# Keys of a strided attention sorted by remainder modulo 4, with new orders of steps

### What does this kernel compute?

```python
STRIDES = [1, 1, 2, 2, 2, 2, 4, 4, 4, 4, 8, 8, 8, 8, 16, 16]

def hepos_attention(x, Wqkv, bqkv, Wout, bout):
    qkv = x @ Wqkv + bqkv
    q, k, v = jnp.split(qkv, 3, axis=-1)
    ...
    for h, stride in enumerate(STRIDES):
        k_s = k[:, h, ::stride, :]
        v_s = v[:, h, ::stride, :]
        scores = jnp.einsum('bqd,bkd->bqk', q[:, h], k_s) * scale
        attn = jax.nn.softmax(scores, axis=-1)
        outs.append(jnp.einsum('bqk,bkd->bqd', attn, v_s))
    out = jnp.stack(outs, axis=1)
    out = out.transpose(0, 2, 1, 3).reshape(B, L, D)
    return out @ Wout + bout

x = x + 0.5 * _L0_ffn_ref(_layernorm(x, axis=-1), ...)    # A
x = x + _L0_attn_ref(_layernorm(x, axis=-1), ...)         # B
x = x + 0.5 * _L0_ffn_ref(_layernorm(x, axis=-1), ...)    # C
x = x + 0.5 * _L1_ffn_ref(_layernorm(x, axis=-1), ...)    # D
x = x + _L1_attn_ref(_layernorm(x, axis=-1), ...)         # E, with its wide network E2
x = x + 0.5 * _L1_ffn_ref(_layernorm(x, axis=-1), ...)    # F
```

### Which lines change?

In stage E the copy into XT now sorts the tokens by their remainder modulo 4: the 128 tokens with remainder 0 come first, then those with remainder 1, 2 and 3. The key products of the heads with strides 1, 2 and 4 and all their value products then read neighbouring columns; strides 8 and 16 read every second and every fourth. The queries come out in the sorted order too, and the copy into AO puts the sums back in the order of the tokens. The softmax and the sums over the keys are as they were. The four ORDER tables are replaced by new ones with the same steps (119 lines of them differ; a few of TensorE's are shown).

```diff
--- before.py
+++ after.py
@@ -40,120 +40,119 @@
 ORDER_PE = """
...
-0:xt.E.0 0:xt.E.1 0:content.E.1 1:xt.C.1 0:content.E.0 1:xt.C.0 1:h1.C.0.0 1:gc.C.0 1:h1.C.0.1
...
-1:tf.C.0.0 0:part.E.0 0:exp.E.3.0 0:shift.E.2 1:h1.C.1.1 1:h1.C.1.0 1:h2.C.1.1 0:part.E.1 1:h2.C.1.0 1:h3.C.1.1
-0:max.E.1.0 1:h3.C.1.0 1:tf.C.1.1 0:max.E.1.1 1:tf.C.1.0 1:h1.C.2.1 0:shift.E.1 1:h2.C.2.1 0:max.E.0.0 1:h3.C.2.1
...
+0:mout.D.1 1:proj.B.0 1:proj.B.1 0:xt.E.0 0:xt.E.1 0:content.E.1 1:xt.C.0 0:content.E.0 1:xt.C.1 1:h1.C.0.0 1:h1.C.0.1
...
+0:max.E.2.0 1:h1.C.1.0 1:h1.C.1.1 1:h2.C.1.0 1:h2.C.1.1 1:h3.C.1.0 1:h3.C.1.1 0:shift.E.2 1:tf.C.1.0 0:exp.E.3.0
+0:part.E.0 0:max.E.1.0 1:tf.C.1.1 0:part.E.1 0:max.E.1.1 0:v.E 1:h1.C.2.1 0:max.E.0.0 0:shift.E.1 1:h2.C.2.1
...
@@ -179,9 +178,11 @@
 
 def tile_of_keys(columns, stride, t):
 
+    n = columns.shape[1] // 4
     if stride > 4:
-        return columns[:, ::stride]
-    return columns[:, (0, 2, 1, 3)[t]::4]
+        return columns[:, 0:n:stride // 4]
+    own = (0, 2, 1, 3)[t]
+    return columns[:, n * own:n * own + n]
 
 
 def exp_rounds(s, g, T):
@@ -726,9 +727,9 @@
                                 parts = [(dst, XT[:, q, f, :])]
                             elif m == 0:
                                 parts = [(dst.rearrange("p (a b c) -> p a b c", a=2, b=2),
-                                          XT[:, q, f, :].rearrange("p (c b a) -> p a b c", a=2, b=2))]
+                                          XT[:, q, f, :].rearrange("p (b a c) -> p a b c", a=2, b=2))]
                             else:
-                                parts = [(dst[:, at:at + T // step], XT[:, q, f, 0:T:step])
+                                parts = [(dst[:, at:at + T // step], XT[:, q, f, 0:P:step // 4])
                                          for at, step in ((0, 4), (P, 8), (P + 64, 16))]
                             for n, (own, x) in enumerate(parts):
                                 last = mm(own, weights, x, f == 0 and n == 0, f == KT - 1)
@@ -1218,7 +1219,11 @@
 
                     src = when_full(act, "xt", s, q, h).rearrange("p (f n) -> p f n", f=KT)
                     dst = XT[:, q, :, tokens(h)]
-                    if s in ("B", "D", "E", "F"):
+                    if s == "E":
+                        n = HALF // 4
+                        own = XT[:, q].rearrange("p f (r c) -> p f c r", r=4)[:, :, n * h:n * h + n]
+                        last = act.activation(own, src.rearrange("p f (c r) -> p f c r", r=4), ACT.Copy)
+                    if s in ("B", "D", "F"):
                         last = act.activation(dst, src, ACT.Copy)
                     for f in range(KT):
                         if s in "AC":
@@ -1331,7 +1336,10 @@
                     before = before_in(added, (s, q, g))
                     if before:
                         when_full(act, "divide", *before)
-                    freed(act.activation(AO[:, q, :], src, ACT.Copy), "sum", s, q, g)
+                    dst = AO[:, q, :]
+                    if s == "E":
+                        dst, src = dst.rearrange("p (c r) -> p c r", r=4), src.rearrange("p (r c) -> p c r", r=4)
+                    freed(act.activation(dst, src, ACT.Copy), "sum", s, q, g)
 
                 def attended(s, q, h):
```

More of the change, by code:

```diff
@@ L42 @@
 ORDER_PE = """
[L43 to L67, removed]
@@ L68 @@
-1:tf.C.0.0 0:part.E.0 0:exp.E.3.0 0:shift.E.2 1:h1.C.1.1 1:h1.C.1.0 1:h2.C.1.1 0:part.E.1 1:h2.C.1.0 1:h3.C.1.1
-0:max.E.1.0 1:h3.C.1.0 1:tf.C.1.1 0:max.E.1.1 1:tf.C.1.0 1:h1.C.2.1 0:shift.E.1 1:h2.C.2.1 0:max.E.0.0 1:h3.C.2.1
-1:h1.C.2.0 1:tf.C.2.1 0:max.E.0.1 1:h2.C.2.0 1:h3.C.2.0 0:v.E 0:max.E.0.2 1:tf.C.2.0 0:exp.E.2.0 1:back.C.1
-0:sum.E.3.0 1:back.C.0 0:sum.E.2.0 0:max.E.0.3 1:xt.D.1 0:divide.E.3 0:exp.E.1.0 1:inner.D.1 0:shift.E.0 1:xt.D.0
-1:inner.D.0 0:exp.E.1.1 1:relu.D.0.1 1:relu.D.1.0 0:sum.E.1.0 1:relu.D.1.3 1:relu.D.0.2 1:relu.D.1.2 0:exp.E.0.0
@@ L73 @@
[L73 to L82, removed]
@@ L83 @@
-1:relu.F.1.0 1:xt.F.0 1:relu.F.0.0 1:xt.F.1 1:relu.F.1.1 1:inner.F.0 1:inner.F.1 1:relu.F.0.3 1:mout.F.0 1:relu.F.1.2
-1:relu.F.1.3 1:mout.F.1
+0:xt.A.1 0:xt.A.0 0:h1.A.0.1 0:gc.A.0 0:h1.A.0.0 0:h2.A.0.1 0:gc.A.1 0:gc.A.2 0:h3.A.0.1 0:h2.A.0.0 0:h3.A.0.0
+0:tf.A.0.1 1:xt.A.1 0:tf.A.0.0 0:h1.A.1.1 0:h1.A.1.0 0:h2.A.1.1 0:h2.A.1.0 0:h3.A.1.1 1:xt.A.0 0:tf.A.1.1 0:h3.A.1.0
+0:tf.A.1.0 0:h1.A.2.1 0:h2.A.2.1 0:h1.A.2.0 0:h2.A.2.0 0:h3.A.2.0 1:gc.A.0 0:h3.A.2.1 0:tf.A.2.1 0:tf.A.2.0 1:gc.A.1
+0:back.A.0 0:back.A.1 1:h1.A.0.0 1:gc.A.2 1:h2.A.0.0 1:h3.A.0.0 1:h1.A.0.1 1:h2.A.0.1 0:xt.B.1 0:xt.B.0 0:latent.B
@@ new lines @@
+1:tf.A.0.0 1:h3.A.0.1 0:kvt.B 0:content.B.0 0:turn.B.0.k 1:tf.A.0.1 0:turn.B.0.q 0:turn.B.1.k 0:turn.B.1.q
+0:content.B.1 0:v.B 1:h1.A.1.1 1:h2.A.1.1 1:h1.A.1.0 0:max.B.0.0 1:h2.A.1.0 1:h3.A.1.1 0:max.B.0.1 1:tf.A.1.1
+1:h3.A.1.0 0:max.B.0.2 1:tf.A.1.0 0:shift.B.0 0:turn.B.2.k 0:exp.B.0.0 0:exp.B.0.1 1:h1.A.2.1 0:turn.B.2.q 0:max.B.1.0
+1:h2.A.2.1 1:h1.A.2.0 0:max.B.1.1 1:h3.A.2.1 1:h2.A.2.0 1:tf.A.2.1 1:h3.A.2.0 0:max.B.1.2 0:sum.B.0.0 0:sum.B.0.1
+0:shift.B.1 1:tf.A.2.0 0:exp.B.0.2 1:back.A.1 0:turn.B.3.k 0:exp.B.1.0 0:sum.B.0.2 1:back.A.0 0:exp.B.1.1 0:turn.B.3.q
@@ new lines @@
+0:max.B.2.0 0:sum.B.1.0 0:exp.B.1.2 1:xt.B.0 0:max.B.2.1 0:sum.B.1.1 0:divide.B.0 0:max.B.2.2 0:sum.B.1.2 0:shift.B.2
+1:xt.B.1 0:divide.B.1 0:exp.B.2.0 1:latent.B 0:sum.B.2.0 0:exp.B.2.1 0:exp.B.2.2 1:kvt.B 0:max.B.3.0 1:turn.B.0.q
+0:sum.B.2.1 0:sum.B.2.2 0:max.B.3.1 0:divide.B.2 1:content.B.0 0:max.B.3.2 1:turn.B.0.k 0:shift.B.3 1:turn.B.1.k 1:v.B
+0:exp.B.3.0 0:exp.B.3.1 0:exp.B.3.2 0:sum.B.3.0 0:sum.B.3.1 1:turn.B.1.q 0:sum.B.3.2 0:divide.B.3 0:att.B.1
+1:max.B.0.0 0:proj.B.1 0:att.B.0 1:max.B.0.1 1:content.B.1 1:max.B.0.2 0:proj.B.0 1:shift.B.0 1:turn.B.2.k 1:exp.B.0.0
@@ new lines @@
+0:xt.C.1 1:turn.B.2.q 1:max.B.1.0 0:xt.C.0 0:h1.C.0.1 1:max.B.1.1 0:h1.C.0.0 0:h2.C.0.1 1:max.B.1.2 0:h2.C.0.0
+0:h3.C.0.0 0:h3.C.0.1 0:gc.C.0 1:shift.B.1 0:gc.C.1 1:exp.B.0.1 0:tf.C.0.1 0:gc.C.2 1:sum.B.0.0 1:exp.B.0.2
+1:sum.B.0.1 1:exp.B.1.0 1:turn.B.3.k 0:h1.C.1.1 1:max.B.2.0 1:sum.B.0.2 0:h2.C.1.1 0:tf.C.0.0 1:max.B.2.1 1:turn.B.3.q
+1:exp.B.1.1 0:h3.C.1.1 1:sum.B.1.0 1:exp.B.1.2 1:divide.B.0 0:h1.C.1.0 1:max.B.2.2 1:sum.B.1.1 0:h2.C.1.0 1:shift.B.2
+1:sum.B.1.2 0:h3.C.1.0 0:tf.C.1.1 0:tf.C.1.0 1:exp.B.2.0 0:h1.C.2.1 1:divide.B.1 0:h1.C.2.0 1:max.B.3.0 0:h2.C.2.1
@@ new lines @@
+1:max.B.3.1 0:h3.C.2.1 0:h2.C.2.0 0:tf.C.2.1 1:max.B.3.2 0:h3.C.2.0 0:tf.C.2.0 1:exp.B.2.1 1:shift.B.3 1:sum.B.2.0
+0:back.C.1 0:back.C.0 1:exp.B.2.2 1:sum.B.2.1 1:exp.B.3.0 1:sum.B.2.2 0:xt.D.1 1:exp.B.3.1 0:xt.D.0 0:inner.D.1
+0:inner.D.0 1:sum.B.3.0 1:exp.B.3.2 1:sum.B.3.1 0:relu.D.1.1 0:relu.D.0.0 1:divide.B.2 1:sum.B.3.2 0:relu.D.0.1
+0:relu.D.0.2 0:relu.D.1.2 1:divide.B.3 0:relu.D.0.3 0:relu.D.1.0 1:att.B.1 0:relu.D.1.3 1:att.B.0 0:mout.D.0
+0:mout.D.1 1:proj.B.0 1:proj.B.1 0:xt.E.0 0:xt.E.1 0:content.E.1 1:xt.C.0 0:content.E.0 1:xt.C.1 1:h1.C.0.0 1:h1.C.0.1
@@ new lines @@
+1:gc.C.0 1:h2.C.0.0 1:h2.C.0.1 1:h3.C.0.0 1:gc.C.1 0:max.E.3.0 1:gc.C.2 1:h3.C.0.1 1:tf.C.0.0 1:tf.C.0.1 0:shift.E.3
+0:max.E.2.0 1:h1.C.1.0 1:h1.C.1.1 1:h2.C.1.0 1:h2.C.1.1 1:h3.C.1.0 1:h3.C.1.1 0:shift.E.2 1:tf.C.1.0 0:exp.E.3.0
+0:part.E.0 0:max.E.1.0 1:tf.C.1.1 0:part.E.1 0:max.E.1.1 0:v.E 1:h1.C.2.1 0:max.E.0.0 0:shift.E.1 1:h2.C.2.1
+1:h1.C.2.0 0:max.E.0.1 1:h3.C.2.1 1:h2.C.2.0 1:tf.C.2.1 0:max.E.0.2 1:h3.C.2.0 1:tf.C.2.0 0:sum.E.3.0 1:relu.D.0.1
+1:back.C.1 0:exp.E.1.0 1:back.C.0 0:divide.E.3 0:exp.E.2.0 0:exp.E.1.1 0:sum.E.2.0 1:xt.D.0 1:xt.D.1 0:max.E.0.3
@@ new lines @@
+1:inner.D.0 1:inner.D.1 1:relu.D.0.3 1:relu.D.1.3 0:shift.E.0 0:exp.E.0.0 0:sum.E.1.0 1:relu.D.1.1 1:relu.D.0.2
+0:divide.E.2 0:sum.E.1.1 1:mout.D.0 1:relu.D.1.2 1:mout.D.1 0:exp.E.0.1 0:sum.E.0.0 0:exp.E.0.2 0:sum.E.0.1
+0:exp.E.0.3 1:xt.E.1 0:divide.E.1 1:xt.E.0 0:sum.E.0.2 1:content.E.1 0:sum.E.0.3 0:divide.E.0 1:part.E.0 0:att.E.0
+0:att.E.1 1:part.E.1 0:proj.E.0 0:proj.E.1 1:content.E.0 1:v.E 1:max.E.3.0 0:xt.E2.0 1:relu.D.1.0 0:xt.E2.1
+1:shift.E.3 1:max.E.2.0 0:up.1.0 1:exp.E.3.0 0:up.0.0 1:shift.E.2 1:sum.E.3.0 1:relu.D.0.0 1:exp.E.2.0 0:up.0.1
@@ new lines @@
+0:up.0.2 1:divide.E.3 1:max.E.1.0 0:up.0.3 1:max.E.1.1 0:up.1.1 1:max.E.0.0 1:shift.E.1 0:down.0 1:max.E.0.1 0:up.1.2
+1:max.E.0.2 0:up.1.3 1:max.E.0.3 0:down.1 1:exp.E.1.0 1:shift.E.0 1:sum.E.2.0 1:exp.E.1.1 1:sum.E.1.0 1:divide.E.2
+1:sum.E.1.1 1:exp.E.0.0 1:exp.E.0.1 1:sum.E.0.0 1:exp.E.0.2 0:xt.F.0 1:sum.E.0.1 0:relu.F.0.2 0:inner.F.0 0:relu.F.1.1
+0:xt.F.1 1:exp.E.0.3 1:divide.E.1 0:relu.F.1.0 0:inner.F.1 1:sum.E.0.2 1:sum.E.0.3 0:relu.F.1.2 1:divide.E.0 1:att.E.1
+0:relu.F.0.3 1:att.E.0 1:proj.E.1 0:relu.F.0.1 0:mout.F.0 1:proj.E.0 1:xt.E2.1 0:relu.F.0.0 1:up.1.0 1:up.1.1
@@ L85 @@
+1:relu.F.0.2 1:xt.E2.0 0:relu.F.1.3 1:up.1.2 1:relu.F.0.1 1:up.1.3 1:up.0.0 1:up.0.1 1:down.1 1:up.0.2 1:up.0.3
+1:down.0 0:mout.F.1 1:relu.F.0.0 1:xt.F.1 1:inner.F.1 1:xt.F.0 1:relu.F.1.2 1:inner.F.0 1:relu.F.1.1 1:relu.F.1.3
+1:relu.F.0.3 1:relu.F.1.0 1:mout.F.0 1:mout.F.1
 """
```

(33 more changed lines are left out.)

80 lines of the change are left out of this document (42 added, 38 removed).

### What did one profiled run look like?

How to read it: one execution, slowest core, us unless ns; L and a number is a source line. 1 busy time by engine, 2 the same in 40 slices (tenths; PEclk the granted TensorE clock), 3 DMA queues, 4 the chain that set the end, 5 groups by cost and what they waited for, 6 DMA issues and landing times.

```text
span 562.2 us, 7630 instructions; the slowest of 8 cores (552.6 to 562.2 us)
## 1 busy us (share of the span) xinstructions
PE 460.2 (82%) x2652; PEld 308.5 (55%) x2652; DVE 327.5 (58%) x712; ACT 263.0 (47%) x483; POOL 135.8 (24%) x147
## 2 busy tenths in 40 slices
...
GB/s 216 132 131 228 100 77 218 232 112 187 96 131 89 203 217 130 188 37 187 2 1 2 28 221 146 1 0 2 17 149 214 17 0 2 0 18 2 1 19 37
DMA packets 32645, 53.29 MB, mean 95 GB/s; under 512 B 5536, under 2 KB 12000, under 8 KB 32512
## 3 DMA queue, kind: packets, MB, share of 16 engines
...
HBM read 33.76 MB, written 22.25 MB: 100 GB/s over the span
## 4 chain that ended last, share of the span: by engine, by line
PE 58%; DVE 21%; ACT 12%; issue 5%; POOL 2%; DMA 1%; DVEq 0%; POOLq 0%; ACTq 0%
PE ps L604 52%; DVE MX L1061 4%; PE ps L631 3%; PE ps L617 3%; ACT PR L1325 3%; DVE XN L980 2%; DVE stats L972 1%; POOL rstd L1407 1%; ACT other L1350 1%; DVE QK L1071 1%; DMA X<-in_L_attn_x 1%; ACT other L1248 1%; ACT L1325 1%; DVE other L990 1%; DVE MX L1055 1%
## 5 line engine op out<-in xcount | busy, mean ns | idle before, releaser
L604 PE MATMUL ps<-QK 64*128 64x256 f32 (+5 forms) x692 | 87.6, 361 | 23.7 <-ACT PR L1325 10.9
L604 PEld LDWEIGHTS ps<-QK 64*128 64x128 f32 x692 | 55.8, 193 | 61.8 <-issue 27.0
L1407 POOL TENSOR_TENSOR rstd<-var,neg_half 128x2 f32<-128x2 f32 (+1 forms) x34 | 25.2, 742 | 230.2 <-DVE var L965 222.5
L1325 ACT ACTIVATE PR<-ps 128x1024 f32<-128x1024 f32 (+3 forms) x74 | 65.6, 935 | 30.5 <-PE ps L604 29.9
L604 PE MATMUL ps<-XT,first 128*128 128x256 f32 x192 | 54.7, 438 | 13.2 <-DVE XT L991 11.0
L1061 DVE TENSOR_REDUCE MX<-ps 128x2 f32<-128x256 f32 (+2 forms) x64 | 48.9, 817 | 24.0 <-PE ps L604 24.0
L604 PEld LDWEIGHTS ps<-XT,first 128*128 128x128 f32 x192 | 40.8, 220 | 22.8 <-issue 15.0
L604 PE MATMUL ps<-other,first 128*128 128x256 f32 x144 | 43.1, 419 | 4.5 <-ACT other L1254 3.0
L1055 DVE TENSOR_REDUCE MX<-ps 128x2 f32<-128x1024 f32 (+6 forms) x32 | 27.5, 903 | 28.4 <-PE ps L604 26.9
L631 PE MATMUL ps<-ident,XN 128*128 128x128 f32 x112 | 21.0, 327 | 22.8 <-DVE XN L980 22.1
L1452 POOL TENSOR_SCALAR_AFFINE_SELECT PR<-PR 128x512 f32<-128x512 f32 (+1 forms) x24 | 19.8, 825 | 72.5 <-ACT PR L1325 72.5
...
## 6 DMA issues: line engine op xcount, KB each, us to landing
...
```

The source lines that it names most:

```text
L604: return pe.matmul(dst, lhsT, rhs, start=start, stop=stop, skip_group_check=True)
L1325: freed(act.activation(PR[0:m, tile_of((s, q, g, r)), 2 * pair:2 * pair + 2, lo:T], ps[0:m, b:b + 2, 0:T - lo], ACT.Exp, scale=SCALE[s]), ...
L1407: pool.tensor_tensor(rstd[:, q, own], var[:, q, own], neg_half[:, own], ALU.pow).then_inc(rstd_ready.sem, 1)
```

### What were the times without the change?

| what | value |
| --- | --- |
| median of 3 runs | 561.25 us (561.02 to 568.34) |
| profiled execution, its own time | 564.17 us |
| its span, slowest core (core 5) | 562.2 us |
| spans of the 8 cores | 552.6 to 562.2 us |
| granted TensorE clock, mean of each core | 0.914 to 0.927 |
| busy: PE, DVE, ACT, POOL | 460.2, 327.5, 263.0, 135.8 us |

### Did it help?

The changed kernel took 521.9 us (median; 521.0 to 522.1 in three of four executions) where the kernel before took 561.0 to 568.3: the ratio is 0.926, 95% interval 0.914 to 0.937.

What follows compares the result with a forecast made beforehand. TensorE was taken to bound the kernel, busy for 460.2 of 562.2 us. The sum was 561 - 7 (strides) + 1 (ScalarE's copies) = 555 us, with a range of 545 to 563, mostly from the orders.

Steps and rivals of the forecast that it cites:

- the one on the orders: Whole kernel, four new ORDER tables: TensorE's 102 us of idle time moves 6 to 8 us either way, nothing in the sum.
- a doubt about the cost of the strides: Stage E: part of the 10 us upper bound may be the clock in these stretches, so 8 us was taken.
- The step on the strides: Stage E key and value products: reading neighbouring columns saves TensorE 8 us, of which 7 us leave the end.
- The step on ScalarE's copies: Stage E, four copies to XT and eight to AO: 0.3 us more each, 3.6 us, 1 us back at the end.
- The rival: Worse interleaving or gathering copies twice as long: idle time grows 21 us, end at 575 us; slower by over 2% had 0.07.

### Why was the prediction wrong?

**The cause of the measured outcome.** The four new orders of steps made most of the gain, and the sorted XT a small part. With the new orders alone the kernel took 528.5 us against 560.8 of the kernel before on the same chip (0.943); with the sorted XT alone it took 557.2 (0.994); both together took 521.9, where the kernel before took 561.0 to 568.3. The prediction had it the other way round: it put 7 us on the strides and nothing, plus or minus 6 to 8 us, on the orders.

**The step that failed** is the one on the orders: that TensorE "does the same other work; its 102 us of idle time can shrink or grow", by 6 to 8 us either way. It fails twice.

First, the size of the idle time that was to be had. With the new orders alone TensorE was idle for 81 us instead of 102. The saving isn't one repaired wait: with the new orders only up to the strided attention the kernel took 542.0 us, with them only from there on 552.6 to 555.6 us, and when the span is cut at marks on TensorE, all five stretches between the start-up and the last 128 us got shorter. What shrank are waits for VectorE's normalised rows (XN), its mixing steps (XT) and its maxima (MX), and for ScalarE's exponentials (PR). Each line has the total in us, the number of waits and the longest. Before:

```profile
PE ps L631 <- DVE XN L980: 22.1, 9, 7.3
PE ps L604 <- ACT PR L1325: 11.4, 11, 3.8
PE ps L604 <- DVE XT L991: 11.0, 6, 6.5
PE ps L604 <- DVE MX L1061: 7.0, 9, 1.5
...
PE ps L617 <- issue: 3.6, 1, 3.6
```

With the new orders alone the largest are these:

```profile
PE ps L628 <- DVE XN L977: 16.0, 6, 7.9
PE ps L601 <- DVE other L1103: 6.8, 1, 6.8
PE ps L601 <- ACT other L1245: 5.3, 6, 0.9
PE ps L601 <- ACT PR L1322: 5.2, 13, 0.9
PE ps L614 <- DVE XT L989: 4.2, 1, 4.2
```

The exponentials (PR) hold TensorE for 5.2 us instead of 11.4, in waits of at most 0.9 us instead of 3.8. The mixing steps that held it for 11.0 us, once for 6.5, now hold it for 2.3. Not all waits shrank: that of 4.2 us for XT, before the transposes behind the mixing, was 3.6 us long before, and those for one of ScalarE's steps in the coupling network (L1245 here, L1248 in the kernel before) grew from 0.8 to 5.3 us in total.

Second, "the same other work" doesn't take the same time; the prediction had the clock only as a doubt about the cost of the strides, and not as something that new orders change. After some of the waits the granted clock falls to 1.2 GHz, and the matmuls behind them take up to twice as long. Behind a wait of 6.5 us for VectorE's first mixing step of sequence 1 eight matmuls took 3.75 us at a granted clock of 0.50. With products of constants put into six waits, in the same orders of steps, the same eight took 1.99 us at 1.00, and the median core took 549.7 us instead of 556.6, with 18.6 us more of matmuls in it. With the new orders alone TensorE was busy for 446.2 us instead of 460.2, and none of these 14 us comes from the strides. They come from the clock: of the time at half clock TensorE was busy for 80 us before (of 97) and for 56 us with the new orders alone (of 72), and half of these 24 us, what the same matmuls would save at full clock, is 12. So a wait that the new orders remove can count twice, once itself and once through the slow matmuls that stood behind it. The Trainium skill describes this on the page TensorE: Matmul & The Clock Gate, section "HAM oscillation — how this bites in real kernels": a wait for data between groups of matmuls puts the array back to half rate, so that the next group starts cold. This trace agrees, with 3.75 against 1.99 us for the same group. What it means for such a forecast is that the mean granted clock of 0.914, which stood on the page before the change, was a second reserve: about 97 of 562 us at half clock, worth at most 40 us, half of the 80 in which TensorE was busy. The new orders alone took the median core's granted clock from 0.919 to 0.946.

**The step on the strides** was right in its mechanism and near in size. It had 8 us less on TensorE; the matmuls with w_qk and w_v gave 8.2 us. It had 7 us at the end; alone the sorted XT gave 3.6 us of time (4 to 7 us by the median core), on top of the new orders 7 us (528.5 to 521.9, on another chip). The mean of 24 wide matmuls hid where it came from: of a group of eight, four with strides and four without, the whole took 5.48 us before and 3.60 after, so that one with a stride cost about twice one without.

**The step on ScalarE's copies** was half wrong, without weight for the sum. It gave each of twelve copies 0.3 us more. The eight into AO, which read PSUM with 512 bytes between elements and write side by side, took 597 ns as before. The four into XT, which write to SBUF 512 bytes apart, took 1079 ns instead of 597, so four times 0.48 us, 1.9 us in all where the prediction had 3.6. How much of it reached the end isn't shown.

**The rival** that it named, new orders that interleave the sequences worse and end at 575 us, was only the bad half of the same unknown. Orders that were replaced as a whole are a change of their own, and the honest range for them was as wide downwards as that rival was upwards.

What stays open: which of the moved steps in the softmax of stage B and in stage C shorten their stretches. With new orders only in the first fifth of the steps, the stretch between the first w_kv products of the two sequences kept 3.7 of its 9.4 us, so the rest hangs on later steps, and none of these was moved by itself. How the gain of the orders divides into shorter waits (21 us) and clock (14 us) is read from the traces; no run changed one without the other.
